# State-space tile 0 ahead of the last two convolution gates, in a fused four-layer attention and state-space kernel

**Profile.** One profiled execution on the slowest core, in us unless ns is written; L12 is line 12 of the kernel. 1 busy time (PEld: TensorE's weight loads), 2 busy tenths in 40 slices (PEclk: granted clock), 3 DMA queues, 4 the chain that ended last, 5 costly groups with the idle time before them and its releaser, 6 DMA issues.

```text
span 1434.9 us, 36575 instructions
## 1 busy us (share of the span) xinstructions
PE 1304.6 (91%) x13656; PEld 982.1 (68%) x13656; DVE 1045.1 (73%) x2335; ACT 1030.6 (72%) x3188; POOL 203.5 (14%) x313
## 2 busy tenths in 40 slices
PE   7999989998999889999988999998899999889855
PEld 6788756665666556677766777776677777667633
DVE  4776756766788788778788887888888788888500
ACT  4565677766778778777777877787787787778532
POOL 2000211111000440000044000003400000350000
PEclk9999999999999999999999999999999999999955
DMA  9232230003121112212111221211122121110100
GB/s 312 79 103 77 78 117 1 1 0 121 52 83 49 54 60 71 64 46 90 58 34 55 65 75 46 89 33 59 34 86 75 42 68 57 60 31 31 45 1 16
DMA packets 69887, 90.47 MB, mean 63 GB/s; under 512 B 5520, under 2 KB 58896, under 8 KB 69328
## 3 DMA queue, kind: packets, MB, share of 16 engines
q1 hardware_dynamic: 69600, 87.87, 18.8%
q0 software_dynamic: 112, 0.26, 0.1%
HBM read 71.33 MB, written 16.78 MB: 61 GB/s over the span
## 4 chain that ended last, share of the span: by engine, by line
PE 72%; DVE 11%; ACT 9%; issue 6%; DMA 1%; SPq 0%; POOL 0%; ACTq 0%; DVEq 0%
PE ps L1484 20%; PE ps L1860 12%; PE ps L1889 9%; PE ps L1498 8%; PE ps L1491 8%; DVE arena L1426 3%; PE ps L1938 3%; PE ps L1843 3%; ACT arena L932 2%; ACT arena L939 2%; PE ps L1561 2%; PE ps L1685 2%; PE ps L1702 2%; DVE arena L1098 2%; ACT R L999 2%
## 5 line engine op out<-in xcount | busy, mean ns | idle before, releaser
L932 ACT ACTIVATE arena<-ps,nmax 128x512 f32<-128x512 f32 x640 | 435.0, 686 | 4.5 <-DVE nmax L1409 1.9
L1484 PE MATMUL ps<-W,arena 128*128 128x128 f32 x2896 | 425.9, 281 | 8.3 <-ACT arena L932 3.3
L1484 PEld LDWEIGHTS ps<-W,arena 128*128 128x128 f32 x2896 | 320.1, 143 | 137.7 <-issue 110.9
L939 ACT COPY arena<-ps 128x512 f32<-128x512 f32 x320 | 187.2, 585 | 157.7 <-PE ps L1484 154.1
L1403 DVE TENSOR_REDUCE nmax<-ps 128x1 f32<-128x512 f32 x320 | 208.4, 684 | 87.7 <-PE ps L1860 51.6
L1426 DVE COPY arena<-ps 128x512 f32<-128x512 f32 x320 | 213.3, 686 | 30.7 <-PE ps L1484 23.3
L1889 PE MATMUL ps<-arena 128*32 128x128 f32 x5120 | 173.0, 276 | 36.7 <-ACT arena L939 36.0
L1860 PE MATMUL ps<-W,arena 32*128 32x512 f32 x1280 | 182.5, 637 | 17.9 <-DVE arena L1426 14.2
L1409 DVE TENSOR_REDUCE nmax<-ps 128x2 f32<-128x1024 f32 x160 | 193.6, 1210 | 0.3
L1889 PEld LDWEIGHTS ps<-arena 128*32 128x32 f32 x5120 | 130.0, 109 | 68.1 <-ACT arena L939 64.3
L545 POOL TENSOR_TENSOR st<-st,W 128x1 f32<-128x1 f32 x80 | 44.2, 553 | 834.1 <-DVE st L1029 824.9
(11 more groups left out here) (249 smaller groups left out, 1690.8 us busy)
## 6 DMA issues: line engine op xcount, KB each, us to landing
W<-keys SPq DMA_DIRECT2D x48, 512.0 KB, 3.6
arena<-values SPq DMA_DIRECT2D x48, 512.0 KB, 5.2
keys<-W SPq DMA_DIRECT2D x16, 448.0 KB, 3.0
values<-W SPq DMA_DIRECT2D x16, 448.0 KB, 3.6
W<-keys SPq DMA_DIRECT2D x16, 256.0 KB, 2.7
arena<-values SPq DMA_DIRECT2D x16, 256.0 KB, 3.3
W<-in_pack SPq DMA_DIRECT2D x1, 3180.0 KB, 10.2
CX<-in_ctx SPq DMA_DIRECT2D x4, 512.0 KB, 12.2
```

Source lines behind the costliest of these rows:

```text
L932: nc.scalar.activation(Pr[:, a, :], ps[:, a, :], ACT.Exp, bias=nmax[:, u % 32:u % 32 + 1], accum_out=den[:, u % 32:u % 32 + 1]).then_inc(s ...
L939: nc.scalar.copy(PT[:, (4 * Q + a) % 8, :, :].rearrange("p k n -> p (k n)"), psT).then_inc(sem("u_ev_act"), 1)
L1484: ins = nc.tensor.transpose(dst[:, k * P:(k + 1) * P], src[:, k * P:(k + 1) * P], ident)
```

**Starting point.**

- median of 3 runs: 1438.24 us
- the profiled execution's own time: 1436.45 us
- its span: 1434.9 us
- TensorE matmul busy: 1304.6 us (91%)
- VectorE busy: 1045.1 us (73%)
- ScalarE busy: 1030.6 us (72%)
- GpSimd busy: 203.5 us (14%)
- mean granted TensorE clock: 0.973

**Computes.**

```python
zxbcdt = _rms(x, norm_w) @ in_proj_w
z, xBC = zxbcdt[..., :512], zxbcdt[..., 512:512 + 768]
dt = softplus(zxbcdt[..., -8:] + dt_bias)
conv = conv_b + sum(padded[:, k:k + L, :] * conv_w[:, k] for k in range(4))
xBC = silu(conv)                          # the gates
xh, Bm, Cm = xBC[..., :512], xBC[..., 512:640], xBC[..., 640:]
# scan over time: h = h * exp(dt * A) + dt * xh * Bm ;  y = h . Cm
y = scan(...) + D_skip * xh
h = x + _rms(y * silu(z), gnorm_w) @ out_proj_w
# then: cross-attention of all four layers with keys and values
# projected from ctx (Wk, Wv of each layer), an FFN, a GELU, a small scan
```

**Modification.** The last two gates leave ScalarE's first loop and become 0.5·a·(1 + tanh(a/2)): ScalarE's tanh inside tile 0, two VectorE passes each, after tile 0's state copy and inside tile 1. The last context tile's first values go to another bank (item[1]), and its second values are projected inside tile 0. VectorE takes tile 0's skip product from ScalarE; GpSimd's second head_rows waits for tile 0's inner product. On ScalarE tile 0's state weights (xw) come ahead of its zt. The order of arrays in the rooms and the places of acc and xpad change. From tile 2 on, the order of the tile loop is as before.

```diff
@@ gpsimd
             pool.wait_ge(sem("m_steps"), 25)
+            pool.wait_ge(sem("m_intra"), 1)
             head_rows(1)
@@ scalar
-            silu(NT - 1, 0)
-            silu(NT - 1, 1)
             nc.scalar.activation(warm[:, :], col("bk3", 0), ACT.Exp)
+            def silu_by_tanh(j):
+                f = number(item_of(NT - 1, j))
+                act.wait_ge(sem("m_fc"), (f + 1) * (CONV - 1))
+                nc.scalar.activation(xc[NB - 1][:, f % XG, :], acc[f % NF], ACT.Tanh, scale=0.5).then_inc(sem("m_gate"), 1)
...
-                    act.wait_ge(sem("m_xr"), k + 1)
-                    for h in range(HM):
-                        ins = nc.scalar.activation(r.y2[...], r.xr[...], ACT.Identity, scale=col("dskip", h))
-                    ins.then_inc(sem("m_xD"), 1)
+                    if k == 0:
+                        scaled_rows()      # waits for m_dec, c_proj 4 * NT, m_xdt; the former xw loop
+                    if k:
+                        through()          # the former y2 loop
                     act.wait_ge(sem("m_z"), Z_AT[k + 1])
                     nc.scalar.activation(r.zt, X[3], ACT.Tanh, scale=0.5).then_inc(sem("m_zt"), 1)
...
+                    if k:
+                        scaled_rows()
+                    else:
+                        silu_by_tanh(0)
+                        silu_by_tanh(1)
@@ vector
-                else:
+                elif k < NT - 1:
                     ctx_values(k)
...
+            def silu_by_tanh(j):
+                f = number(item_of(NT - 1, j))
+                t = xc[NB - 1][:, f % XG, :]
+                dve.wait_ge(sem("m_gate"), 1 + j)
+                nc.vector.tensor_scalar(t, t, 0.5, 0.5, ALU.mult, ALU.add).then_inc(sem("m_fc"), 1)
+                dve.wait_ge(sem("m_fc"), NB * XG * (CONV - 1) + 1 + j)
+                nc.vector.tensor_tensor(t, t, acc[f % NF], ALU.mult).then_inc(sem("m_silu"), 1)
...
-                if k == 1:
-                    dve.wait_ge(sem("m_silu"), NB * XG)
...
                     dve.wait_ge(sem("m_xr"), k + 1)
+                    if k == 0:
+                        nc.vector.tensor_tensor(hv(r.xdt), hv(r.xr), wide(dts[:, 10, k, :], HP), ALU.mult).then_inc(sem("m_xdt"), 1)
                     dve.wait_ge(sem("m_E"), k + 1)
                     nc.vector.tensor_tensor(r.seg, r.seg, X[0][:, P:2 * P]..., ALU.mult).then_inc(sem("m_M"), 1)
...
-                    nc.vector.tensor_tensor(hv(r.xdt), hv(r.xr), ...).then_inc(sem("m_xdt"), 1)
+                    if k == 0:
+                        nc.vector.tensor_tensor(hv(r.y2), hv(r.xr), wide(w("dskip"), HP), ALU.mult).then_inc(sem("m_xD"), 1)
+                        ctx_values(NT - 1)
+                    else:
+                        nc.vector.tensor_tensor(hv(r.xdt), hv(r.xr), ...).then_inc(sem("m_xdt"), 1)
...
+                if k == 1:
+                    silu_by_tanh(1)        # after the residual sum of tile 0
...
                         nc.vector.tensor_copy(Hst[:, b, :], X[3]).then_inc(sem("m_H"), 1)
+                        if k == 0:
+                            silu_by_tanh(0)
@@ tensor
+                if k == NT - 1:
+                    pe.wait_ge(sem("m_fa"), NB * XG)
+                proj(dst[:, 0:256], "wv0", cT[s][0], 256)      # dst is item[1] for the last tile
+                proj(dst[:, 256:384], "wv1", cT[s][0], 128).then_inc(sem("c_proj"), 1)
+            def more_values(k):            # the second values: wv2, wv3
...
-            pe.wait_ge(sem("c_act"), NT)
...
                         ins.then_inc(sem("m_cs"), 1)       # tile 0, after the decay sums
+                        more_values(NT - 1)
```

More of the change, by code:

```diff
@@ L365, in build @@
         NF = 4
+        acc = [a1.take(T) for _ in range(NF)]
         xpad = [a1.take(T + CONV - 1) for _ in range(NF)]
-        acc = [a1.take(T) for _ in range(NF)]
         early = xc[NB - 1][0:1, :, :].rearrange("p g t -> p (g t)")
@@ L380, in build, with __init__ @@
         class Room:
-            def __init__(self, at, seg, i):
-                self.y, self.y2, self.xdt, self.zt, self.xr, self.xw, uT = (at.take(DI) for _ in range(7))
-                self.uT = uT.rearrange("p (k n) -> p k n", k=4)
+            def __init__(self, at, seg, i, order):
+                rows = {name: at.take(DI) for name in order}
+                self.y, self.y2, self.xdt, self.zt = rows["y"], rows["y2"], rows["xdt"], rows["zt"]
+                self.xr, self.xw = rows["xr"], rows["xw"]
+                self.uT = rows["uT"].rearrange("p (k n) -> p k n", k=4)
                 self.seg = seg.rearrange("p (h n) -> p h n", h=HM)
@@ L389, in build @@
         seg1 = a2.take(HM * P)
-        rooms = [Room(Carve(W[:, PLAN["wk0"][0]:PLAN["wprog3"][0]]), seg0, 0), Room(a2, seg1, 1)]
+        rooms = [Room(Carve(W[:, PLAN["wk0"][0]:PLAN["wprog3"][0]]), seg0, 0, ("xr", "xdt", "y2", "zt", "y", "uT", "xw")),
+                 Room(a2, seg1, 1, ("y", "uT", "y2", "xdt", "zt", "xr", "xw"))]
         dAm = sb("dAm", [P, 2, HM, P], BF16)
@@ L444, in early_out, with values_bank @@
             return at[:, i % 2 * D:i % 2 * D + D]
+        def values_bank(k):
+            return side[k % 2][0] if k < NT - 1 else item[1]
         warm = sb("warm", [P, 1])
@@ L685, in ctx_values @@
                 act.wait_ge(sem("c_proj"), 4 * k + 3)
-                nc.scalar.copy(VS[k % 2][:, 0:384], side[k % 2][0][:, 0:384]).then_inc(sem("c_act"), 1)
+                nc.scalar.copy(VS[k % 2][:, 0:384], values_bank(k)[:, 0:384]).then_inc(sem("c_act"), 1)
             def keep_xT(b):
@@ L798, in _, with scaled_rows, through @@
                 if k < NT:
-                    act.wait_ge(sem("m_xr"), k + 1)
-                    for h in range(HM):
-                        ins = nc.scalar.activation(r.y2[:, h * HP:(h + 1) * HP], r.xr[:, h * HP:(h + 1) * HP], ACT.Identity,
-                                                   scale=col("dskip", h))
-                    ins.then_inc(sem("m_xD"), 1)
+                    def scaled_rows():
+                        if k < FT:
+                            if k == 0:
+                                act.wait_ge(sem("m_dec"), 1)
+                                act.wait_ge(sem("c_proj"), 4 * NT)
+                            act.wait_ge(sem("m_xdt"), k + 1)
+                        for h in range(HM if k < FT else 0):
+                            ins = nc.scalar.activation(r.xw[:, h * HP:(h + 1) * HP], r.xdt[:, h * HP:(h + 1) * HP], ACT.Identity,
+                                                       scale=dec[:, 1, k, h:h + 1])
+                        if k < FT:
+                            ins.then_inc(sem("m_xw"), 1)
+                    if k == 0:
+                        scaled_rows()
+                    def through():
+                        act.wait_ge(sem("m_xr"), k + 1)
+                        for h in range(HM):
+                            ins = nc.scalar.activation(r.y2[:, h * HP:(h + 1) * HP], r.xr[:, h * HP:(h + 1) * HP], ACT.Identity,
+                                                       scale=col("dskip", h))
+                        ins.then_inc(sem("m_xD"), 1)
+                    if k:
+                        through()
                     act.wait_ge(sem("m_z"), Z_AT[k + 1])
@@ L1248, in _ @@
                         dve.wait_ge(sem("m_intra"), k - 1)
-                    nc.vector.tensor_tensor(hv(r.xdt), hv(r.xr), wide(dts[:, 10, k, :], HP), ALU.mult).then_inc(sem("m_xdt"), 1)
+                    if k == 0:
+                        nc.vector.tensor_tensor(hv(r.y2), hv(r.xr), wide(w("dskip"), HP), ALU.mult).then_inc(sem("m_xD"), 1)
+                        ctx_values(NT - 1)
+                    else:
+                        nc.vector.tensor_tensor(hv(r.xdt), hv(r.xr), wide(dts[:, 10, k, :], HP), ALU.mult).then_inc(sem("m_xdt"), 1)
                     if k >= 2:
@@ L1525, in ctx_values @@
             def ctx_values(k):
-                X, s = side[k % 2], k % 2
+                s, dst = k % 2, values_bank(k)
                 if k == 0:
                     pe.wait_ge(sem("par_v"), 16)
-                proj(X[0][:, 0:256], "wv0", cT[s][0], 256)
-                proj(X[0][:, 256:384], "wv1", cT[s][0], 128).then_inc(sem("c_proj"), 1)
+                if k == NT - 1:
[3 more added lines that the diff above has]
+            def more_values(k):
+                X, s = side[k % 2], k % 2
                 pe.wait_ge(sem("c_keys"), k + 1)
@@ L1604, in _ @@
                 if k < NT - 1:
+                    more_values(k)
                     items(k, 1)
```

**Effect.** The edit hardly moved the run time (-0.46%).

| | before | after |
|---|---|---|
| median | 1436.92 us (5 runs, 1436.50 to 1438.46) | 1431.19 us (5 runs, 1430.97 to 1431.21) |
| the profiled execution's own time | 1436.45 us | 1431.07 us |
| its span | 1434.9 us | 1429.5 us |
| mean granted TensorE clock | 0.973 | 0.974 |

The ratio is 0.9954, with a 95% interval of 0.9943 to 0.9965: the change takes 5.7 us off the medians, 5.4 us off the spans of the two traces. The kernel before was run again beside the experiments, with medians of 1437.75 us (24 runs) and 1438.11 us (14 runs); the ratios given for the experiments are against these. Its times lie in groups: 1436.1 to 1436.9, 1437.6 to 1438.5, and two near 1440.2.

A forecast was written before the change was run, and what follows sets the result against it. The prediction took the path into tile 0 to run through VectorE, then ScalarE, whose in-order queue held TensorE. It took 6.5 us off, gave back 0.7 and at most 0.3, net 5.6: 1438.2 - 5.6 = 1432.6 us, range 1430.3 to 1435.3.

The forecast's parts named there:

- ScalarE's in-order queue: At the handover to tile 0: ScalarE stands behind the last two gates; its values copy moves from 182.94 to near 176.9.
- The convolution passes end 1.5 us earlier: Before tile 0 on VectorE: with the second GpSimd L591 operation waiting, the six passes end near 179.1 instead of 180.62.
- VectorE then needs 4.1 us: In tile 0: xdt, mask product, skip product, context values and gate; state product starts near 183.2, 6.5 us less.
- The delayed GpSimd product costs 0.7 us: In tile 0: the delayed L591 runs beside VectorE's y passes, giving back about 0.7 us on the square tile 1 awaits.
- The gates' VectorE passes cost up to 0.3 us: After tile 0's state copy and in tile 1's 1.1 us gap: passes of 1.1 us each cost at most 0.3.
- From tile 1 on the shift carries to the end: Loop from tile 1: same TensorE, VectorE and ScalarE alternation binds as before, so the net 5.6 us stays.
- The way to a slower kernel: Tile 0: short TensorE stops keep the clock near 0.53, 8.5 us work nearly doubles, 1441.1 us; chance of slower 0.03.

**Why the forecast held, and what it left out.**

The change takes 5.7 us off, from 1436.9 to 1431.2 us. The main cause: two Silu gates on ScalarE, which had to wait for VectorE's last convolution pass, no longer stand in ScalarE's queue ahead of state-space tile 0, where the table load and tile 0's first copies stood behind them. The measure is the start of tile 1's z, the projection that waits for ScalarE's copy of that tile's transposed rows: 193.60 us before and 187.90 after. Put back alone, the gates push it from 187.90 to 192.30 us, 4.4 of the 5.7, of which up to 1.6 is the low clock that their wait brings back. Moved alone, with two filler products whose results are never read and which keep TensorE from idling, they bring it from 193.60 to 189.03, 4.6 us. Against the kernel before with its own idle stretch filled as well (193.00) it is 4.0 us; that pair has the full clock on both sides.

- *ScalarE's in-order queue, not TensorE or VectorE, keeps tile 0 waiting.* So it was. Its copy of the transposed rows was forecast near 176.9 us and started at 176.78; it had started at 182.84.
- *The convolution passes end 1.5 us earlier with one GpSimd product out of the way, near 179.1.* They ended at 179.09. With GpSimd's wait taken out again the second pass took 2.28 us, as before, instead of 0.76.
- *VectorE then needs 4.1 us, and the state product starts near 183.2 instead of 189.68.* It started at 183.18, but not by VectorE's work alone, which is what the sum counted. VectorE was done with the context values at 182.09 and then idle for 0.25 us: it waited for ScalarE, whose state weights (2.02 us, started once VectorE had made xdt) and tanh of z (0.49) ended last. The sum left that path out. The two paths were 0.25 us apart, so part of the exact match is luck.
- *The delayed GpSimd product costs 0.7 us on tile 0's last VectorE product.* The mechanism was right and the term a little small: the product (y times gate) took 1.77 us instead of 0.69, 1.1 us more. With GpSimd released after it, tile 1's z started 0.85 us earlier, which is what it cost there, since tile 0's state product and tile 1's first products filled the rest.
- *The gates' VectorE passes cost up to 0.3 us in tile 1.* They cost nothing: 0.42 and 0.69 us end at 193.3, and the addition that waits for the inner product starts at 193.38. The two misses nearly cancel: measured it is 6.5 - 0.9 - 0.0 = 5.6 us. (With the full 0.3 us the forecast's own terms give 6.5 - 0.7 - 0.3 = 5.5; its 5.6 takes the gates at 0.2.)
- *From tile 1 on the shift carries to the end.* Tile 1's z and the first attention product both start 5.7 us earlier, the span ends 5.4 us earlier.
- *The way to a slower kernel: a clock that stays low through tile 0.* In the changed kernel it did not come about, but it got too little weight in the forecast. With only the gates moved and no filler, TensorE idled for 2.1 us ahead of the inner product, ran at half clock until about 190 us, and tile 1's z started only 1.4 us earlier than before. Without that fall it started 3.2 us earlier, so it cost 3.2 us, not the forecast's 8.5, and did not last through a tile. The forecast treated the clock as a side effect of the wait; that holds for the kernel before (with the idle stretch filled, z took 1.98 us instead of 3.63 and only 0.6 us was gained), and not for the half-way version, where most of the gain hung on it.

So the parts of the change do not add up one by one: at tile 1's z the gates alone give 1.4 us and all the rest alone 1.3, together 5.7. (By the medians each alone gives 2.2 to 2.3 us against 1437.75.) At full clock the gates are worth 4.0 to 4.6, and the rest adds 1.1 and also keeps TensorE's pauses short enough in tiles 0 and 1 (1.30 us at most, ahead of tile 1's z) that no low clock shows. Which piece of the rest keeps them short was not taken apart further; taking out GpSimd's wait alone was enough to bring the low clock back.

The forecast time, 1432.6 us, started from a median of 1438.24 us and took 5.6 us off; the median over five runs is 1436.92, 1.3 us lower, so the difference was nearer than the level. With 1437.75 and 1438.11 us as medians of the kernel before in later runs, the gain by medians is anything from 5.7 to 6.9 us, so the match within 0.1 us is partly luck; the traces, 5.7 us at tile 1's z and 5.4 in the spans, bear the 5.6 out.

**What to carry to other kernels.**

Where an engine runs in order, look for work of the old stage that waits for a slower engine and stands ahead of the first step of the new stage; if its result is needed only tiles later, it can go behind that step. Judge such a move with its neighbours in place: when one part of a reordering is timed alone, look at the granted clock of the stretch first, as a new pause of 2 us on TensorE hid two thirds of the gain here (1.4 us left of 4.6). And a delayed GpSimd operation should land beside VectorE operations with an input from PSUM, or beside ones that nothing waits for: here one with two inputs in SBUF and one with a single input there were both held up.

**What the runs showed of the hardware.**

**GpSimd holds VectorE up rather than slowing it.** A 128x512 VectorE operation with two inputs in SBUF that started during a GpSimd product ended about 0.55 us after that product, whether it had started 1.2 or 1.7 us before the product's end. So in the kernel before: GpSimd's two products ended at 172.83 + 4.20 = 177.03 us, and the second convolution pass at 175.31 + 2.28 = 177.59. From the timeline of the changed kernel (start, us, engine, line, operation):

```profile
183.03 1.90 POOL L598 TENSOR_TENSOR dAm<-UT,W 128x1024 bf16<-128x1024 bf16 x1 [8.29 <-PE ps L1748]
...
183.71 1.76 DVE L1319 TENSOR_TENSOR W<-W 128x512 f32<-128x512 f32 x1
...
187.52 1.89 POOL L598 TENSOR_TENSOR dAm<-UT,W 128x1024 bf16<-128x1024 bf16 x1
...
187.88 1.22 DVE L1275 TENSOR_TENSOR arena<-arena,ps 128x1024 f32<-128x1024 f32 x1 [0.74 <-ACT arena L800]
```

L1319, tile 0's product y times gate, ended at 183.71 + 1.76 = 185.47, GpSimd at 184.93. L1275, tile 1's mask product, has one input from PSUM and took its usual 1.22 us beside the same GpSimd product. With GpSimd released later, its product from 184.54 to 186.44 met the first gate's pass, one input and a plain scale, which started at 184.91 and took 1.81 us instead of 0.41; it was off the path there. So a single input in SBUF does not keep an operation free of it. The Trainium skill, page "SBUF — State Buffer", section "Who interferes with whom", says that a VectorE instruction with two SBUF inputs contends with a GpSimd instruction that reads SBUF, and that the port pair they share is "an exclusive lock"; the trace agrees: L1319 took 1.76 us instead of 0.69 and ended 0.54 us after GpSimd.

**The clock fell in or behind pauses of 1.8 to 4.6 us, and sometimes within the steady loop.** It has two levels in every trace here, 0.5 and 1.0 (1.2 and 2.4 GHz). The Trainium skill, page "TensorE: Matmul & The Clock Gate", section "What's actually happening", names the same two levels and no others; the trace agrees, 0.50 and 1.00 in the stretches above. The falls in tile 0 came in or within 2 us behind pauses of TensorE of 1.76 us (the changed kernel with GpSimd's wait taken out), 2.08 (only the gates moved), 3.05 (the gates put back) and 4.57 (the kernel before). After 1.30 us in the changed kernel, and 0.36 us with only the gates moved and fillers added, it did not fall. Nor did it after 1.71 us, ahead of tile 1's z with the gates put back, where the clock read 1.00 from 187 to 200 us; a pause only 0.05 us shorter than the shortest one with a fall behind it, so pause lengths alone do not tell here when the clock falls. The state-space loop has pauses of up to 1.4 us a tile in its later part, in the traces without a fall as well; it showed a fall in four of the eight traces, near 300, 306 (twice) and 324 us, as here in the kernel with only the gates moved:

```profile
303.00:306.00 3.00, 1.59 (x11) 0.97 (x10) 1.13 (x2) 1.80 (x6) 0.74 (x2) 1.00 0.00 0
306.00:309.00 3.00, 3.00 (x7) 1.66 (x8) 2.42 (x3) 0.89 (x3) 0.00 (x0) 0.54 0.00 0
```

In those four traces the way from tile 1's z to the first score product is 149.2 us, in the other four 147.5. These 1.7 us are the likely source of the steps between runs of one kernel (1436.1 to 1436.9 and 1437.6 to 1438.5 us for the kernel before, with two runs near 1440.2); that each step is such a fall was not traced run by run. The kernel before was traced in an execution of the lower group, 1436.45 us, without the fall. Of its 38 runs beside the experiments 24 lie in the upper group or above, while the five of the changed kernel lie within 0.24 us, so a difference of medians can hold up to one such step that the change did not cause. This is why the kernels are compared at tile 1's z, ahead of these falls.
